# Segment maxima of a graph layer: one reduction over ranks for each pair of halves, and a later bias add

**Profiler page.** One profiled execution on the slowest core, in us unless ns is written; L12 is line 12 of the kernel. 1 busy time (PEld: TensorE's weight loads), 2 busy tenths in 40 slices (PEclk: granted clock), 3 DMA queues, 4 the chain that ended last, 5 costly groups with the idle time before them and its releaser, 6 DMA issues.

```text
span 4182.5 us, 86513 instructions
## 1 busy us (share of the span) xinstructions
PE 2945.1 (70%) x19988; PEld 2213.7 (53%) x19988; DVE 2474.7 (59%) x10126; ACT 1835.6 (44%) x5913; POOL 3047.7 (73%) x3143
## 2 busy tenths in 40 slices
PE   5677668876666666666666678777886777768757
PEld 3455446654444444444444456666665555546645
DVE  5466438863333333333343368888885777748867
ACT  4444444454444444444444444444444444443435
POOL 5777777777777777777777777777777777777740
PEclk8577558865555555555555578888886888858878
DMA  7899974411111111111111143433322333224434
GB/s 297 334 381 376 344 276 119 119 26 26 25 26 26 26 26 26 26 26 26 25 26 26 47 116 105 119 107 118 105 80 67 85 95 94 66 61 122 126 91 135
DMA packets 410045, 454.49 MB, mean 109 GB/s; under 512 B 65003, under 2 KB 381461, under 8 KB 409621
## 3 DMA queue, kind: packets, MB, share of 16 engines
q1 hardware_dynamic: 309876, 401.37, 29.2%
q0 software_dynamic: 100000, 51.40, 5.1%
HBM read 221.50 MB, written 231.02 MB: 108 GB/s over the span
## 4 chain that ended last, share of the span: by engine, by line
POOL 47%; issue 22%; DVE 12%; PE 10%; DMA 7%; POOLq 1%; ACT 1%; DVEq 1%; SPq 0%; ACTq 0%
POOL sorted_rows L443 47%; DVE peak_ps L819 4%; DMA sorted_rows<-edges,position 4%; PE misc_ps L535 3%; DMA edges<-in_edge_attr 3%; PE start_ps L504 2%; DVE raised L802 2%; PE place_ps L508 1%; DVE picked L748 1%; PE same_ps L477 1%; DVE raised L831 1%; PE place_ps L510 1%; DVE hot_owner L739 1%; ACT start_sb L627 1%; PE same_ps L480 1%
## 5 line engine op out<-in xcount | busy, mean ns | idle before, releaser
L443 POOL DMA_INDIRECT sorted_rows<-edges,position x3125 | 3038.8, 972 | 982.6 <-issue 937.3
L508 PE MATMUL place_ps<-start_sb,lent 98*128 98x128 bf16 x3125 | 858.9, 275 | 968.0 <-DVE rank_f L748 965.0
L627 ACT ACTIVATE start_sb<-start_ps 98x128 bf16<-98x128 f32 x3125 | 867.5, 278 | 1210.3 <-PE place_ps L510 597.0
L748 DVE CUSTOM_DVE_ANT_0 picked<-place_ps,hot_owner 128x128 bf16<-128x128 f32 x3125 | 864.4, 290 | 411.3 <-PE place_ps L510 356.7
L504 PE MATMUL start_ps<-hot_owner,hot_block 128*98 128x128 bf16 x3125 | 945.6, 303 | 176.1 <-ACT start_sb L627 133.8
L508 PEld LDWEIGHTS place_ps<-start_sb,lent 98*128 98x128 bf16 x3125 | 390.5, 125 | 1064.7 <-DVE rank_f L748 1045.1
L510 PE MATMUL place_ps<-hot_owner,lent 128*128 128x128 bf16 x3125 | 873.7, 280 | 0.0
L504 PEld LDWEIGHTS start_ps<-hot_owner,hot_block 128*98 128x98 bf16 x3125 | 470.7, 151 | 756.0 <-ACT start_sb L627 631.8
L760 DVE SCALAR_TENSOR_TENSOR position<-rank_c,src_f 128x5 int32<-128x5 f32 x625 | 104.0, 166 | 1182.4 <-DMA sorted_rows<-edges,position 1142.1
L480 PE MATMUL same_ps<-lent 98*128 98x128 bf16 x3125 | 706.0, 285 | 0.0
L648 ACT ACTIVATE lent<-hot_t_ps 98x256 bf16<-98x256 bf16 x625 | 239.8, 384 | 1018.6 <-PE hot_t_ps L464 1017.9
(11 more groups left out here) (84 smaller groups left out, 1732.2 us busy)
## 6 DMA issues: line engine op xcount, KB each, us to landing
sorted_rows<-zeros SPq DMA_DIRECT2D x110, 1568.0 KB, 17.1
win<-sorted_rows SPq DMA_DIRECT2D x56, 1344.0 KB
edges<-in_edge_attr SPq DMA_DIRECT2D x625, 80.0 KB
sorted_rows<-edges,position POOLq DMA_INDIRECT x3125
win<-sorted_rows SPq DMA_DIRECT2D x28, 1008.0 KB
win<-sorted_rows SPq DMA_DIRECT2D x14, 1680.0 KB
win<-sorted_rows SPq DMA_DIRECT2D x14, 1568.0 KB
win<-sorted_rows SPq DMA_DIRECT2D x14, 896.0 KB
```

Of the source, the lines that this page charges most:

```text
L443: nc.gpsimd.indirect_dma_start(out=rows[:, :], out_offset=bass.IndirectOffsetOnAxis(ap=position[:, t:t + 1], axis=0), in_=edges[:, k, j * ...
L508: nc.tensor.matmul(place_slot(j), hot_block_t[:, slot, j * P:(j + 1) * P], start_sb[:, j, :], start=True, stop=False)
L627: nc.scalar.activation(start_sb[:, j, :], start_ps[0:BLOCKS, 0:P], ACT.Copy)\
L748: nc.vector.tensor_tensor_reduce(out=picked[:, j, :], in0=place_slot(j), in1=hot_owner[:, t, :], scale=1.0, scalar=0.0, op0=ALU.mult, op1= ...
```

**Timings so far.**

- time, median of 3 runs: 4179.78 us (4178.42 to 4182.02)
- span of the profiled execution: 4182.5 us
- busy: PE / VectorE / ScalarE / GpSimd: 2945.1 / 2474.7 / 1835.6 / 3047.7 us
- GpSimd's indirect DMA issues: 3125, busy 3038.8 us, idle before them 982.6 us
- VectorE, maxima in `peak_ps` (L819): 581 instructions, 329.8 + 35.5 us
- VectorE, `x_sb` plus `b_sb` (L898): 1 instruction, 6.67 us

**Computes.**

```python
seg_sum = jax.ops.segment_sum(edge_attr, row, num_segments=N)
seg_max = jax.ops.segment_max(edge_attr, row, num_segments=N)
cnt = jax.ops.segment_sum(jnp.ones((edge_attr.shape[0], 1)), row, num_segments=N)
seg_mean = seg_sum / jnp.maximum(cnt, 1.0)
seg_max = jnp.where(cnt > 0, seg_max, 0.0)
h = jnp.concatenate([seg_sum, seg_max, seg_mean, u[batch]], axis=1)
h = jax.nn.relu(h @ W1 + b1)
return x + h @ W2 + b2
```

**Patch.** The maxima over the ranks of a pair were depth - 1 `tensor_tensor` instructions, the first of two slices of `raised` and the others of a slice and `peak`, half of them in the chunk's third group and half in its fourth. They are now one `tensor_reduce` over a view of `raised` with the rank innermost, all of it in the third group. `keep_peak` stays in the fourth. The add of `b2` to `x` waits in addition until the rows of the last group slot have landed.

```diff
-    pair_steps = [6 + d for d in depth[:LAST]] + [2 * last_steps]
+    pair_steps = [8] * LAST + [2 * last_steps]
...
-                def take_ranks(s, steps, a, z):
-
-                    for r in range(max(a, 1), z):
-                        prior = raised[:, :, 0, :] if r == 1 else peak
-                        if r > 1:
-                            dve.wait_ge(unit_step, steps + (r + 5))
-                        nc.vector.tensor_tensor(peak, raised[:, :, r, :], prior, ALU.max).then_inc(unit_step, 1)
+                def take_peak(s, steps):
+                    nc.vector.tensor_reduce(peak, raised[:, :, 0:depth[s], :].rearrange("p h r n -> p h n r"),
+                                            axis=AXIS_X, op=ALU.max).then_inc(unit_step, 1)
 
                 def keep_peak(s, col, steps):
-                    dve.wait_ge(unit_step, steps + (depth[s] + 5))
+                    dve.wait_ge(unit_step, steps + 7)
...
                         if g == 2:
                             dve.wait_ge(win_raised, p * 2 + 4)
-                            take_ranks(of, steps, 0, half)
+                            take_peak(of, steps)
                         if g == 3:
-                            take_ranks(of, steps, half, depth[of])
                             keep_peak(of, col, steps)
...
                 dve.wait_ge(x_loaded, q * (16 * (len(X_SPANS) + 1)) + 16 * (len(X_SPANS) + 1))
+                dve.wait_ge(edges_sent[GROUPS - 1], q * (CHUNKS * 16 * GROUP) + CHUNKS * 16 * GROUP)
                 nc.vector.tensor_tensor(x_sb[:, :].rearrange("p (b n) -> p b n", n=NODE_OUT),
```

More of the change, by code:

```diff
@@ L855, in chunk @@
                         of, p, f, r, steps = pair
-                        col, half = f * SLOTS, depth[of] // 2
+                        col = f * SLOTS
                         if g in (0, 1):
```

**Outcome.** The edit cost 4.1% of the run time.

| | median | ratio to the kernel before |
|---|---|---|
| before | 4180.9 us (4178.42 to 4182.79, 4 runs) | |
| changed | 4353.24 us (4351.85 to 4354.07, 4 runs) | 1.041, 95% interval 1.0397 to 1.0422 |

The change made the kernel 172 us slower. The profiled execution has a span of 4350.8 us, against 4182.5 us.

A forecast was written before the change was run, and what follows sets the result against it. The prediction took GpSimd's row of indirect issues to bound the kernel from start to end. From 4,180 us, -5.9 us for the late add and -5 us for the first maxima summed to -11 us: 4,169 us, 8 times in 10 between 4,160 and 4,179.

The forecast's parts named there:

- GpSimd's row of issues is the pace, and it hardly ever waits for a position.: Whole kernel: GpSimd's 3,125 indirect issues and their gaps make some 3,976 of 4,180 us, with hardly any wait for positions.
- The 56 reductions take some 310 us, at 1.1 ns an element, so VectorE gets 55 us less work.: VectorE's maxima: reductions of some 310 us replace 581 maxima of 365 us, sized from a 1,344-element pass in 1.56 us.
- Off the path, a change of VectorE's work is worth nothing.: VectorE: its 55 us less work alone is worth nothing, since the end doesn't wait for VectorE.
- The reduction in one piece in the third group costs nothing in the sum; only if GpSimd runs dry by 1 us a chunk, or the reduction is slower than sized, is it 4,215 us.: Third group: a piece up to 7 us delays positions; about 4,215 us if GpSimd runs dry or the reduction is slower.
- a side case at 0.11: The strongest way to the other side, about 4,215 us; the chance given for a slower kernel was 0.11.
- The late add of b2 brings 5.9 us.: Kernel's end: issues end 6.1 us earlier without the add beside them; the add gives back about 0.2, net -5.9 us.
- Without the first maximum of each pair, with its two SBUF sources, 5 us come back.: Issues beside each pair's first maximum: 0.05 to 0.2 us saved for each of 56, -3 to -11 us, taken as -5.

**Why the prediction was wrong.**

The forecast was 4,169 us, 11 us less than before; the changed kernel took 4353 us, 172 us more.

The main cause, outright: the loss comes from the one reduction, and from two things in it that make each other dearer. It reads its ranks 896 bytes apart, which took 1.72 ns an element, where the same reduction over neighbouring addresses took 1.07; so VectorE's maxima took 490.8 us in place of the 365.3 us of the `tensor_tensor` row. And it puts all of them into the third of a chunk's five groups, where they had stood in the third and the fourth, so that VectorE and TensorE, which hand each other the tiles of every group, wait for each other. GpSimd, which sets the pace, then ran out of positions and edges: its idle time grew by 184.9 us. Of the growth 77.9 us are waits for edges, whose loads stand in SyncE's queue behind its waits for TensorE's sums (1164.0 us of them, before 565.8). The medians, all with the late add of b2:

| VectorE's maxima | busy | in the third and fourth group | all in one | price of one group |
|---|---|---|---|---|
| reduction, neighbouring addresses | 306 us (315 in two pieces) | 4169.0 us | 4208.4 us | 39 us |
| row of maxima, as before | 365 us | 4174.6 us | 4280.2 us | 106 us |
| reduction, strided | 491 us (504 in two pieces) | 4225.1 us | 4353.2 us | 128 us |

Down a column the work differs, along a row its place (the reductions in two pieces had 9 to 13 us more work than in one). 4169.0 us was measured on another chip, where the kernel before took 1.4 us more; against each chip's own kernel before, 39 us becomes 41 us. With the maxima in two groups the added work costs 4225.1 - 4174.6 = 50.5 us; with the row of maxima, placement costs 105.6 us; the two together cost 178.6 us, more than their sum. Which of the two is larger depends on where one starts. From the kernel before, placement is (105.6 to 128 us, against 50.5 to 73 us for the added work). From the changed kernel, neighbouring addresses brought back 144.9 us and the spread over two groups 128.2 us. Neither repair alone brings the whole time back.

Point by point:

- **GpSimd's row of issues is the pace, and it hardly ever waits for a position.** Right for the kernel before, and misread as a guarantee. That nothing waited showed that the stock of positions never ran out, not how large it was. In the stage with 12 ranks VectorE was busy for 332 of 400 us and had little time to catch up. GpSimd went from 313 to 261 issues in 400 us there, and lost none in the stage with 9 ranks.
- **The 56 reductions take some 310 us, at 1.1 ns an element, so VectorE gets 55 us less work.** This step failed. The rate came from a pass over neighbouring addresses; the reduction with those took 306.2 us, but the change's strided one took 490.8 us, 125.5 us more than the row. That 306.2 us met the sizing is partly luck: the pass took 1.56 us over 1,344 elements, 1.16 ns each, and at that rate the sum would have been 331 us. The Trainium skill, page "SBUF — State Buffer", section "Door 1: The DMA port swizzle (why `[64,N]` ≈ `[32,N]`)", says that each access that crosses to a new 16-byte line of SBUF pays a penalty. The trace agrees in kind: 1.72 against 1.07 ns an element. The page "VectorE: DVE Perf Modes", section "The perf-mode tier table (the rule you actually need)", of the Trainium skill lists only the 1× mode for this reduction, as for a float32 `tensor_tensor`. With neighbouring addresses the trace agrees: 1.07 ns an element, and 1.16 ns for a `tensor_tensor` over 1,344 elements (1.56 us). With the stride the reduction was slower than the `tensor_tensor`, and the measured 1.72 ns decides.
- **Off the path, a change of VectorE's work is worth nothing.** For less work in two groups the runs agree: with the reduction in two pieces over neighbouring addresses, 50 us less work than the row, the kernel took 4169.0 us, near the 4174.6 us of the row. For more work it fails: in the same two groups the added work cost 50.5 us.
- **The reduction in one piece in the third group costs nothing in the sum; only if GpSimd runs dry by 1 us a chunk, or the reduction is slower than sized, is it 4,215 us.** Leaving the placement at nothing is the second step that failed. The right mechanism was named, but as a side case at 0.11, with one cause or the other and not both, and its price was too low: 56 us on top of 4,169 us is 4,225 us already. The placement, with the work of before, cost 105.6 us, which is 1.9 us for each of 56 chunks on average; with the strided piece a chunk with 12 ranks took 38.3 us in place of 31.9, 6.4 us more. What was overlooked stands in the code: in each of the chunk's first four groups TensorE sums half the ranks of one half of `win`, 2.5 to 3.8 us with 12 ranks in the traces. VectorE's maxima had stood beside two of these sums. In one group, VectorE runs longer than TensorE's sum there, and TensorE's other sum has nothing to run beside.
- **The late add of b2 brings 5.9 us.** Right: alone it brought 6.1 us (2 to 10 us by its interval). The add had held one issue up for 7.07 us in place of 0.96, and run later it fits in a load's time. The Trainium skill, page "SBUF — State Buffer", section "Who interferes with whom", says that a VectorE instruction with two SBUF inputs contends with a GpSimd instruction that reads SBUF. The 7.07 us bear that out.
- **Without the first maximum of each pair, with its two SBUF sources, 5 us come back.** The traces bear the size out. GpSimd's issues were busy for 3025.1 and 3027.2 us in the two kernels with the late add and the row of maxima, and for 3018.3 to 3021.6 us in the five with a reduction, the changed kernel among them: 5.6 us less on average. That the first maximum is what held them up was not run by itself, and the medians can't settle it: the reduction in two pieces over neighbouring addresses was 13.0 us under its kernel before and the late add alone 6.1 us under its own, but the intervals (0.9959 to 0.9984 and 0.9977 to 0.9995) overlap.

What remains argued, not shown: that it is the empty group that costs, rather than the piece's length. For it speaks that moving the same strided piece from the third group to the fourth left the time (4349.4 us) and gave the idle time to another wait, behind TensorE's 3.78 us of sums. Length alone doesn't decide either: with 9 ranks a piece of 6.97 us cost GpSimd no issue (157 in 200 us both times), while with 12 ranks a piece of 5.76 us over neighbouring addresses left it 299 issues in 400 us, where the two halves left it 315. A chunk with 9 ranks has less other work as well, so this doesn't settle it. A kernel with one long piece and other VectorE work beside the other sum would tell; it was not run.

**What to carry to other kernels.**

That an engine never waits tells that its suppliers are ahead, not by how much. Before one supplier's work is merged into a long piece, look at how busy that supplier is in each stage and at what the other engines do beside each part of it. Where two engines hand tiles to each other, spread the extra work of both over the same groups; here that was worth 39 to 128 us. Take the time of a strided access from a row with that stride, never from one with neighbouring addresses; and a longer instruction that replaces many is no saving before its ns per element is known.

**What the runs showed of the hardware.**

- `tensor_reduce` over float32 in SBUF, output in PSUM: 1.07 ns an element with neighbouring addresses (5,376 elements in 5.76 us), 1.72 ns with 896 bytes between them (9.25 us). With the stride the 15-rank reduction's 6,720 elements took 11.47 us, 1.71 ns each.
- The strided reduction was slower than the row of `tensor_tensor` that it replaced: 9.25 us against 11 x 0.628 = 6.9 us for 12 ranks, although the row also reads `peak` back each time but the first.
- The reduction with one SBUF source didn't hold up GpSimd's indirect issues: the issue that began at 2720.74, while the 9.24 us reduction ran, took 0.96 us. The add with two SBUF sources held one for 7.07 us.
